# An attention and expert kernel on one core: gating placed between the leading maxima, last sums scaled by a product, experts' results added by VectorE

## The chip, the cores and the metric

The kernel runs on one core of a Trainium2 chip. The metric is the device time of one execution in microseconds (us). The engines are TensorE (PE), VectorE (DVE), ScalarE (ACT), GpSimd (POOL) and SyncE (SP), which here only issues DMAs. SBUF is on-chip memory of 128 partitions, PSUM holds eight banks that PE writes, and DRAM is reached by DMA alone.

## The reference

Tokens x (4 batches of 1024, 128 channels, float32) are normalised to xn. The result is x + attention(xn) + experts(xn).

```python
xn = _layernorm(x, axis=-1)
# attention: 16 heads of 8 channels
x = xn + pos_encoding
Q, K, V = (proj(Wq, bq), proj(Wk, bk), proj(Wv, bv))
logits = einsum('bhqd,bhkd->bhqk', Q, K) / scale * scale_matrix
out = einsum('bhqk,bhkd->bhqd', softmax(logits), V) * (1.0 + yellow * eps_adaptive)
x = x + out @ Wo.T + bo
a = (x - mean) / sqrt(var + eps_rby) * gamma_rby + ln_beta
# experts: each token goes to the best 2 of 8
probs = softmax(xn @ gate_w + gate_b)
mask = one_hot(top_k(probs, 2)).sum(axis=1) > 0
h1 = relu(einsum('th,ehf->etf', xn, w1) + b1)
f = einsum('eth,te->th', einsum('etf,efh->eth', h1, w2) + b2, mask)
```

## The kernel before

**Attention.** The work is cut into 16 units (a batch, four heads) of two windows each (512 queries): 32 windows. A window has eight steps over 128 keys. In each step PE makes four heads' logits (`logits`, L694), ACT their exponentials (L1047), and PE multiplies them with V (`product`, L705), one step behind. V has a column of ones, so bank 6 gathers, per head in a block of 32 rows, eight rows of sums and the rows of denominators. The row maxima are made two windows ahead, in 16 items a window: PE makes logits of 128 queries by 1024 keys (L659), DVE reduces them (L1306). They are negated, turned by PE (L675), copied by ACT, split by POOL into three bf16 parts (`split_max`), and SP loads these rows (`load_max`, L481) beside Q, so that the logits come out less their maximum.

**Precision.** Q and K are each split into three bf16 parts (`parts`), stored to DRAM and loaded as stacked rows `QS`, `KS` (L464, L470), unit by unit. DVE splits batch 0; for the others ACT copies and POOL subtracts.

**Experts.** The gating runs on DVE as one chain (L1244 to L1301, `route_chain`), each step waiting for the one before, with ACT's exponential and two PE products (L836, L837) inside. It gives each token two slots; POOL scatters the tokens to `slot_rows` (L1506), which a 4.6 MB `fill` has set. From window 6 to 29 (`FFN_FIRST`), three blocks of 128 slots a window run among the steps: POOL gathers weights (L1519), adds b2 and scatters results to `y_rows` (L1531). After the last one POOL adds `y_rows` to `X` with two accumulating DMAs of 2 MB (L1681).

**Front.** The tokens are normalised, turned by PE (L589), multiplied with the gate (L597) and, with positions added, with Wq, Wk, Wv (L610, L623, L637). The gating comes next, then the maxima of windows 0 and 1 with the projections of batches 2 and 3 between the items, then window 0.

**End.** For each batch, sums and denominators go to DRAM (`attn_sums`) and come back with channels on partitions; they are divided, projected (`wo`), joined with positions and normalised. For batches 0 to 2 this lies beside windows. For the last batch it comes in two halves of 512 tokens: `quotient`, `project_half`, `half_statistics`, `half_normalise`.

**Order.** All of it is written out by hand per engine; each engine and each DMA queue runs in program order, with semaphores between them.

## Time and profile before

| | us |
|---|---|
| median of 3 runs | 950.78 (950.3 to 952.18) |
| the profiled run, its own time | 950.41 |
| its span | 948.6 |
| first exponential | 138.77 |
| last product of window 31 ends | 917.8 |
| PE busy | 826.4 (87%) |
| DVE busy | 739.7 (78%) |
| ACT busy | 689.6 (73%) |
| POOL busy | 443.7 (47%) |

The span is from the first to the last instruction; the run's time has a little around it. Busy shares are means over a front, a long even middle and an end, and each of these has to be read by itself.

### The profile page before, as it was taken

The page shows a single profiled execution, that of the slowest core. Times are in us where ns is not written, and L with a number is a line of the kernel's source. Part 1 is how long each engine was busy: PE and PEld are TensorE (multiplying, and loading weights), DVE is VectorE, ACT ScalarE, POOL GpSimd, SP SyncE. Part 2 cuts the span into 40 slices and gives each one's busy share as a digit, 9 for nine tenths or more (in the row PEclk, how much of TensorE's full clock was granted, in tenths as well). Part 3 has the DMA queues.
Part 4 walks back from the last instruction along what each step waited for, and adds up shares of the span by engine and source line. Part 5 has one row for each costly group of instructions (what it writes and reads, how often), then busy time and mean ns, then how long its engine had stood idle before and what let it go on. Part 6 is the DMA issues. An engine that isn't in the chain of part 4 may idle for free.

```text
span 948.6 us, 16269 instructions
## 1 busy us (share of the span) xinstructions
PE 826.4 (87%) x5621; PEld 316.7 (33%) x5621; DVE 739.7 (78%) x849; ACT 689.6 (73%) x1491; POOL 443.7 (47%) x634
## 2 busy tenths in 40 slices
PE   1673859999999999999999999999999999999761
PEld 1551211111143433434344344433434334343111
DVE  7968888999977799687778797887777897876016
ACT  2221337888888888888888888888888887888670
POOL 4535647666244534455633535455535344464300
PEclk9765879999999999999999999999999999999785
DMA  8126534321242443334252634233333532230783
GB/s 290 65 67 192 119 91 131 90 80 58 64 143 74 129 135 116 105 96 134 64 155 70 179 97 132 74 117 111 111 97 103 166 103 90 68 114 12 98 126 107
DMA packets 69743, 103.69 MB, mean 109 GB/s; under 512 B 12654, under 2 KB 47598, under 8 KB 69534
## 3 DMA queue, kind: packets, MB, share of 16 engines
q0 software_dynamic: 22944, 55.77, 21.2%
q1 hardware_dynamic: 43914, 45.03, 16.3%
q10 hardware_dynamic: 2804, 1.85, 0.7%
q8 instruction: 46, 0.75, 0.3%
q14 instruction: 35, 0.29, 0.1%
HBM read 75.30 MB, written 31.02 MB: 112 GB/s over the span
## 4 chain that ended last, share of the span: by engine, by line
PE 33%; issue 20%; POOL 14%; DVE 11%; ACT 11%; DMA 8%; SPq 3%; ACTq 0%; POOLq 0%; DVEq 0%
PE bank L705 11%; PE bank L659 10%; ACT shared L1047 6%; PE bank L730 4%; DMA shared<-weight_rows,weight_row 4%; ACT shared L1028 4%; POOL shared L1519 3%; DVE row_max L1306 3%; PE bank L742 3%; PE bank L694 3%; POOL y_rows L1531 2%; SPq L481 2%; POOL shared L1528 1%; DMA y_rows<-shared 1%; POOL VS L1489 1%
## 5 line engine op out<-in xcount | busy, mean ns | idle before, releaser
L1306 DVE TENSOR_REDUCE row_max<-bank 128x1 f32<-128x1024 f32 x512 | 614.6, 1220 | 136.8 <-PE bank L659 132.6
L1047 ACT ACTIVATE shared<-bank 128x512 f32<-128x512 f32 x1024 | 541.5, 611 | 94.1 <-PE bank L694 88.9
L694 PE MATMUL bank<-QS,KS 51*128 51x512 bf16 x1024 | 320.7, 389 | 17.1 <-DMA QS<-max_parts 6.0
L659 PE MATMUL bank<-KS,QS 48*128 48x512 bf16 x1024 | 305.6, 388 | 29.8 <-DVE row_max L1306 18.0
L705 PE MATMUL bank<-shared,VS 128*32 128x512 f32 x2048 | 276.5, 612 | 0.7 <-ACT shared L1047 0.7
L659 PEld LDWEIGHTS bank<-KS,QS 48*128 48x128 bf16 x1024 | 60.3, 94 | 297.0 <-issue 141.8
L1489 POOL COPY VS<-V 128x32 f32<-128x32 f32 x128 | 25.9, 212 | 229.7 <-PE bank L705 229.5
L694 PEld LDWEIGHTS bank<-QS,KS 51*128 51x128 bf16 x1024 | 70.9, 94 | 94.3 <-ACT shared L1047 70.8
L1519 POOL DMA_INDIRECT shared<-weight_rows,weight_row x72 | 69.7, 968 | 45.8 <-DMA shared<-weight_rows,weight_row 31.7
L1028 ACT ACTIVATE shared<-bank,shared 128x128 f32<-128x128 f32 x288 | 82.4, 368 | 11.1 <-PE bank L730 11.1
L1531 POOL DMA_INDIRECT y_rows<-shared x72 | 73.1, 1015 | 29.7 <-POOL shared L1528 20.0
L742 PE MATMUL bank<-shared 128*128 128x128 f32 x576 | 83.2, 287 | 2.4
L730 PE MATMUL bank<-shared 128*128 128x128 f32 x576 | 83.4, 288 | 0.0
L730 PEld LDWEIGHTS bank<-shared 128*128 128x128 f32 x576 | 69.7, 191 | 28.1 <-issue 28.1
L742 PEld LDWEIGHTS bank<-shared 128*128 128x128 f32 x576 | 69.7, 191 | 21.4 <-ACT shared L1047 19.7
L1506 POOL DMA_INDIRECT slot_rows<-XN,slot x64 | 62.4, 974 | 26.3 <-issue 17.7
L705 PEld LDWEIGHTS bank<-shared,VS 128*32 128x32 f32 x2048 | 40.5, 108 | 92.6 <-issue 90.2
L1528 POOL TENSOR_TENSOR shared<-shared 128x128 f32<-128x128 f32 x72 | 32.5, 452 | 36.2 <-ACT shared L1039 35.8
L1400 DVE RECIPROCAL work<-work 128x512 f32<-128x512 f32 x2 | 6.7, 3348 | 47.2 <-DMA work<-attn_sums 47.2
L1039 ACT COPY shared<-bank 128x256 f32<-128x256 f32 x72 | 26.4, 366 | 15.2 <-PE bank L711 14.9
L589 PE MATMUL bank<-ident,XN 128*128 128x128 f32 x32 | 7.8, 423 | 24.6 <-DVE XN L1155 19.5
L919 ACT ACTIVATE q<-bank,bqk,coef 128x1024 f32<-128x1024 f32 x4 | 4.8, 1200 | 27.3 <-PE bank L610 22.9
(206 smaller groups left out, 528.9 us busy)
## 6 DMA issues: line engine op xcount, KB each, us to landing
slot_rows<-shared SPq DMA_DIRECT2D x1, 4644.0 KB, 14.3
shared<-slot_rows SPq DMA_DIRECT2D x24, 193.5 KB
attn_sums<-sums SPq DMA_DIRECT2D x128, 32.0 KB
X<-y_rows POOLq DMA_DIRECT2D x2, 2048.0 KB, 19.6
q_parts_rows<-parts SPq DMA_DIRECT2D x24, 128.0 KB
QS<-max_parts SPq DMA_DIRECT2D x192, 2.0 KB
work<-attn_sums SPq DMA_DIRECT2D x6, 512.0 KB, 5.5
KS<-k_parts_rows SPq DMA_DIRECT2D x31, 96.0 KB
```

The lines of the kernel that those rows point to most:

```text
L659: last = mm(bank[:, 2 * (i % 2) + c, :], QS[rows, q:q + P], KS[rows, k:k + CH], start=True, stop=True)
L694: mm(logits_bank(t, u, wide, steps), KS[rows, k:k + P], QS[rows, q:q + CH], start=True, stop=True).then_inc(tile_ready, 1)
L705: last = mm(bank[32 * u:32 * u + 32, 6, :], VS[:, t, u, :], probs[:, t % 2, turn_of(u), :], start=(t == 0), stop=(t == STEPS - 1))
L730: last = mm(tile_bank(n)[:, m * BLOCK:(m + 1) * BLOCK], WB[:, k, m * P:(m + 1) * P], YX[:, place(i, k, 1), BLOCK:2 * BLOCK], start=True, s ...
L742: last = mm(to[:, 0:D], HID[:, m, :], WB[:, k, F + m * D:F + (m + 1) * D], start=m == 0, stop=m == FT - 1)
L1028: last = nc.scalar.activation(HID[:, m, :], tile_bank(n)[:, m * BLOCK:(m + 1) * BLOCK], ACT.Relu, bias=WB[:, k, B1_AT + m:B1_AT + m + 1])
L1047: nc.scalar.activation(probs[:, t % 2, u, :], logits_bank(t, u, wide, steps), ACT.Exp).then_inc(tile_out, 1)
L1306: v_.tensor_reduce(row_max[:, half, n:n + 1], two_banks(2 * (i % 2)), AX_X, ALU.max).then_inc(item_read, 1)
L1506: pool.indirect_dma_start(out=slot_rows, out_offset=bass.IndirectOffsetOnAxis(ap=slot[:, s, t:t + 1], axis=0), in_=XN[:, t, :], in_offset= ...
L1519: pool.indirect_dma_start(out=WB[:, j % IN_WINDOW, :], out_offset=None, in_=weight_rows, in_offset=bass.IndirectOffsetOnAxis(ap=weight_row ...
L1528: ch.link(tt(rows, rows, WB[:, k, B2_AT:B2_AT + D], ALU.add))
L1531: pool.indirect_dma_start(out=y_rows, out_offset=bass.IndirectOffsetOnAxis(ap=XR[:, i % 4, k, D:D + 1].bitcast(U32), axis=0), in_=rows, in ...
```

## The change

**Front.** DVE normalises all batches (POOL did 1 and 2). ACT makes batch 0's bf16 copies, DVE the subtractions; SP stores each part as soon as it is made, and loads the first unit part by part, with ACT. The maxima of window 0 come before the gating; gate logits of batches 2 and 3 and the projections of batch 1 stand between their items. Two items of window 1's maxima and the projections of batch 2 lie beside the gating, and the projections of batch 3 between the remaining items. POOL splits batches 2 and 3 alone, in windows 4, 5, 7, 8 and 9, and SP stores them in windows 6 and 10. The fill is 4 rows per partition, repeated 18 times, and is stored behind the loads of unit 1.

**End.** The sums of the last unit stay in SBUF. DVE takes reciprocals of the whole block, PE moves those of the denominators to the sums' rows by a 0/1 matrix (`mover`), DVE multiplies, and PE projects them with `wo_last`, four heads' rows of `wo` at the blocks' places, adding to the projection of the other 96 channels. The first half's part of this stands inside window 31. `y_rows` is loaded plainly in two times four DMAs of 512 KB into `XN` and `V`, and DVE adds it to `X`. POOL finds the inverse roots of half 0.

```diff
-                    store_q(sp, 0)
-                    sp.wait_ge(q_stored, NC * PARTS_STORES)
-                    sp.wait_ge(k_stored, PARTS_STORES)
-                    load_unit(0, halves=(0,))
+                    for n, (q_made, k_made) in enumerate(((q_read, k_read), (q_second, k_second), (q_parts, k_parts))):
+                        sp.wait_ge(q_made, 1 if n else 2)
...
                     load_unit(1)
-                    store_parts(1)
+                    sp.wait_ge(fill_made, 1)
+                    sp.dma_start(slot_rows.rearrange("(r p n) c -> p r (n c)", p=P, n=FILL),
...
+                    store_parts(1)
                     load_max(0)
-                    store_parts(2)
                     load_max(1)
-                    store_parts(3)
                     load_unit(2)
...
+                        if w == NW - 2:
+                            sp.wait_ge(y_placed, SLOT_BLOCKS * 16)
+                            sp.wait_ge(xpb_ready, B)
+                            load_results(0)
                         load_max(w + 1)
...
+                    sp.wait_ge(sums_stored, (NW - NC) * (U * 16) + CREDIT_SUMS)
+                    sp.wait_ge(outT_ready, B - 1)
+                    for m, dst in ((1, denom), (0, numer)):
+                        sp.dma_start(dst[0:LATE_ROWS], attn_sums[m, B - 1, 0:LATE_ROWS]).then_inc(sums_in, 16)
+                    sp.wait_ge(v_staged, NU * STEPS)
+                    load_results(1)
...
+                    FIRST_AT, LAST_AT = 5, 4
+                    pe.wait_ge(xnT_ready, 3)
+                    for i in range(ITEMS):
+                        if i == 1:
+                            pe.wait_ge(v_read, 1)
+                        max_item(i, 0, 0)
+                        if i == 1:
+                            gate_logits(2)
+                        if i == 3:
+                            gate_logits(3)
+                            pe.wait_ge(late_in, 3 * 16)
+                            turned(bank[0:E, 7, 0:D], b2_in[:], ident[:]).then_inc(b2_turned, 1)
+                        project_beside(1, i - FIRST_AT)
...
+                    for i in range(2, ITEMS):
+                        max_item(i, 1, 1, turned=5)
+                        if i == 3:
+                            turn_max(0, 4)
+                        project_beside(3, i - LAST_AT)
...
+                    def behind(t):
+
+                        if t == 4:
+                            project_others(0)
+                            move_shares(0, slice(0, CH), 1)
+                        if t == 6:
+                            project_last(0, 1)
...
+                    add_results(0, range(B))
+                    other_quotients()
+                    dve.wait_ge(sums_out, NW - 1 + CREDIT_PAIR)
+                    v.reciprocal(inverse[:, 0, :], sums[:, 0, :]).then_inc(shares_ready, 1)
+                    add_results(1, range(0, 2))
+                    scale_sums(0, slice(0, CH), 1)
+                    add_results(1, range(2, B))
                     half_statistics(0)
                     half_normalise(0)
-                    quotient(1)
+                    for n, cols in enumerate(LAST_COLS):
+                        dve.wait_ge(last_sums, n + 1)
+                        v.reciprocal(inverse[:, 1, cols], sums[:, 1, cols]).then_inc(shares_ready, 1)
+                    for n, cols in enumerate(LAST_COLS):
+                        scale_sums(1, cols, 2 + n)
+                    half_result(0)
                     half_statistics(1)
                     half_normalise(1)
+                    half_result(1)
...
+                    SPLIT_PIECES = {4: (2, range(0, 4)), 5: (2, range(4, 8)), 7: (3, range(0, 2)), 8: (3, range(2, 5)), 9: (3, range(5, 8))}
```

Where the maxima start, PE's queue before has (bank holds the results; QS and KS are the split Q and K, ids after "waits" are semaphores):

```order
L637 MATMUL bank<-wv,work 128x128 x7
L836 MATMUL bank<-shared,below 128x8 [waits ranks_counted]
L837 MATMUL bank<-shared,ones 128x8
L659 MATMUL bank<-KS,QS 128x512 [waits unit_in,item_read,v_read,k_read]
L659 MATMUL bank<-KS,QS 128x512
L659 MATMUL bank<-KS,QS 128x512 [waits item_read]
```

In the kernel after the change, PE's queue has at the first maxima:

```order
L655 MATMUL bank<-ident,XN 128x128 x7
L726 MATMUL bank<-KS,QS 128x512 [waits item_read,unit_in,xnT_ready]
L726 MATMUL bank<-KS,QS 128x512
L726 MATMUL bank<-KS,QS 128x512 [waits item_read,v_read]
L726 MATMUL bank<-KS,QS 128x512
L663 MATMUL bank<-gw,work 128x8 [waits xnT_ready]
L663 MATMUL bank<-gw,work 128x8 x7
L726 MATMUL bank<-KS,QS 128x512 [waits item_read]
```

The maxima no longer stand behind the two products of the gating (which wait for `ranks_counted`), but behind the last turn of tokens, with the gate's products behind the second item.

SP's queue at the end of the windows, before (the sums go out, the maxima's rows come in, then sums out and in again):

```order
L491 DMA attn_sums<-sums 2x8x512 x3
L481 DMA QS<-max_parts 1x8x128 [waits max_in,maxT_parts]
L481 DMA QS<-max_parts 1x8x128 x5
L491 DMA attn_sums<-sums 2x8x512 [waits sums_stored,sums_out]
L491 DMA attn_sums<-sums 2x8x512 x3
L562 DMA work<-attn_sums 128x512 [waits sums_stored]
```

And SP's queue there after the change:

```order
L525 DMA attn_sums<-sums 2x8x512 x3
L546 DMA XN<-y_rows 128x8x128 [waits xpb_ready,y_placed]
L546 DMA XN<-y_rows 128x8x128 x3
L515 DMA QS<-max_parts 1x8x128 [waits max_in,maxT_parts]
L515 DMA QS<-max_parts 1x8x128 x5
L628 DMA work<-attn_sums 96x1024 [waits outT_ready,sums_stored]
L628 DMA work<-attn_sums 96x1024
```

The four loads of experts' results now stand on SP's queue ahead of the last maxima's rows, and the last two stores of sums are gone.

PE's queue inside window 31, after the change (before there were only logits and products here):

```order
L772 MATMUL bank<-shared,VS 32x512 x3
L955 MATMUL bank<-wo,work 128x128 [waits maxT_ready,outT_ready]
L955 MATMUL bank<-wo,work 128x128 x3
L963 MATMUL bank<-k32,below 128x512 [waits shares_ready]
L761 MATMUL bank<-QS,KS 128x512 [waits tile_out] x4
```

The steps 5 to 7 of window 31 now stand behind a wait for DVE's quotients and reciprocal.

## Rows read from the trace of the kernel before

**Rows 1.** The page's 40 slices of the span, busy tenths of PE.
```profile
PE   1673859999999999999999999999999999999761
```

**Rows 2.** Stretches: length; busy us of PE, PEld, DVE, ACT, POOL; clock, DMA share, GB/s.
```profile
40.00:60.00 20.00, 17.31 (x82) 16.75 (x80) 14.20 (x19) 4.32 (x4) 8.92 (x4) 0.50 0.33 99
...
110.00:133.20 23.20, 14.85 (x49) 4.47 (x49) 19.88 (x19) 3.02 (x4) 9.33 (x13) 0.76 0.50 111
...
183.40:204.10 20.70, 19.52 (x131) 3.94 (x130) 19.06 (x18) 17.32 (x36) 16.34 (x25) 1.00 0.33 97
265.00:290.03 25.03, 24.47 (x182) 9.81 (x181) 19.48 (x18) 21.39 (x50) 12.46 (x16) 1.00 0.42 131
```

**Rows 3.** Timeline of PE, front: start us, us, engine, line, op, count, idle before.
```profile
45.64 3.42 PE L597 MATMUL bank<-gw,work 128*128 128x8 f32 x16
...
60.74 3.50 PE L610 MATMUL bank<-work,wq 128*128 128x512 f32 x4
64.08 1.88 PE L623 MATMUL bank<-work,wk 128*128 128x512 f32 x4
...
88.90 2.16 PE L659 MATMUL bank<-KS,QS 48*128 48x512 bf16 x4 [6.45 <-DVE row_max L1306]
```

**Rows 4.** Timeline of DVE, front.
```profile
34.07 2.80 DVE L1170 TENSOR_TENSOR q<-q,parts 128x1024 f32<-128x1024 f32 x1
...
44.35 1.23 DVE L1170 TENSOR_TENSOR k<-k,parts 128x1024 f32<-128x1024 f32 x1
...
60.76 0.42 DVE L1244 TENSOR_TENSOR shared<-bank,gb_row 128x256 f32<-128x256 f32 x1 [6.42 <-PE bank L597]
...
61.67 1.76 DVE L1247 TENSOR_TENSOR shared<-shared,few 128x256 f32<-128x256 f32 x1
...
70.70 7.21 DVE L1273 TENSOR_TENSOR shared<-shared 128x256 f32<-128x256 f32 x4
...
87.62 4.70 DVE L1306 TENSOR_REDUCE row_max<-bank 128x1 f32<-128x1024 f32 x4
94.06 13.94 DVE L1306 TENSOR_REDUCE row_max<-bank 128x1 f32<-128x1024 f32 x12 [1.74 <-PE bank L659]
...
118.10 10.42 DVE L1306 TENSOR_REDUCE row_max<-bank 128x1 f32<-128x1024 f32 x9 [3.23 <-PE bank L659]
```

**Rows 5.** Timeline of ACT, first exponentials.
```profile
138.77 3.03 ACT L1047 ACTIVATE shared<-bank 128x512 f32<-128x512 f32 x6
```

**Rows 6.** Timeline of SP, issues of DMAs in the front.
```profile
86.37 18.66 SPq L527 DMA_DIRECT2D weight_rows<-in_w  x4
...
117.75 8.14 SPq L481 DMA_DIRECT2D QS<-max_parts  x6
```

**Rows 7.** Timeline of SP, issue of the last maxima's rows.
```profile
885.54 9.66 SPq L481 DMA_DIRECT2D QS<-max_parts  x6
```

**Rows 8.** Timeline of PE, end.
```profile
899.13 1.04 PE L694 MATMUL bank<-QS,KS 51*128 51x512 bf16 x4 [5.99 <-DMA QS<-max_parts]
...
916.76 1.06 PE L705 MATMUL bank<-shared,VS 128*32 128x512 f32 x8 [0.67 <-ACT shared L1047]
924.86 2.08 PE L885 MATMUL bank<-wo,work 128*128 128x128 f32 x8 [7.04 <-DVE work L1401]
```

**Rows 9.** Timeline of DVE, end.
```profile
920.73 3.35 DVE L1400 RECIPROCAL work<-work 128x512 f32<-128x512 f32 x1 [47.15 <-DMA work<-attn_sums]
...
945.32 0.69 DVE L1432 TENSOR_TENSOR work<-work,X 128x512 f32<-128x512 f32 x1
```

**Rows 10.** DMA issues: out<-in, queue, count, KB each, median us to landing.
```profile
slot_rows<-shared SPq DMA_DIRECT2D x1, 4644.0 KB, 14.3
...
X<-in_x SPq DMA_DIRECT2D x3, 512.0 KB, 8.8
```

**Rows 11.** Timeline of POOL, first and last of 13 root operations of batch 1.
```profile
632.93 0.20 POOL L1571 TENSOR_SCALAR r<-v 128x8 int32<-128x8 int32 x1
...
636.33 0.20 POOL L1576 TENSOR_TENSOR r<-r,s 128x8 f32<-128x8 f32 x1
```

More of the change, by code:

```diff
@@ L168, in build @@
         k_stored = sem("k_stored")
+        q_part_stored = [sem(f"q_part_stored{n}") for n in range(PARTS)]
+        k_part_stored = [sem(f"k_part_stored{n}") for n in range(PARTS)]
         fill_set = sem("fill_set")
@@ L216, in build @@
         result_out = sem("result_out")
+        last_cleared = sem("last_cleared")
+        last_rows_in = sem("last_rows_in")
+        last_sums = sem("last_sums")
+        y_in = [sem(f"y_in{s}") for s in range(2)]
+        x_added = sem("x_added")
+        shares_ready = sem("shares_ready")
+        shares_moved = sem("shares_moved")
+        last_ready = sem("last_ready")
         def two_banks(i):
@@ L368, in build @@
             XR = share(1).rearrange("p (i t c) -> p i t c", i=4, c=D + 1)
+            fill = share(1)[:, 0:FILL * (D + 1)].rearrange("p (n c) -> p n c", c=D + 1)
             WB = share(2).rearrange("p (i c) -> p i c", i=IN_WINDOW)
@@ L757, in project, with pair @@
                         last.then_inc(proj_ready, 1)
-                    def pair(w, at, steps=(), after=(), i=None, ahead=True, items=True, turn=True, tail_of=None):
+                    def pair(w, at, steps=(), after=(), i=None, ahead=True, items=True, turn=True, tail_of=None, behind=None):
                         ahead_at = (at + LEAD) % (2 * RING)
@@ L800, in pair @@
                             last_product(t)
+                            if behind is not None:
+                                behind(t)
                     def window(w, tail_of=None):
@@ L877, in _, with project_others @@
                     assert banks_back(steps_of(NW - LEAD - 1)) == 2
[L878 to L883 removed]
+                    def project_others(h):
+                        pe.wait_ge(outT_ready, B)
+                        pe.wait_ge(maxT_ready, NW - 1 + CREDIT_TURNED)
                         for t in range(HT):
[L885 to L887 removed]
+                            mm(bank[:, 2 + h, t * P:(t + 1) * P], outT[0:LATE_ROWS, (h * HT + t) * P:(h * HT + t + 1) * P],
+                               wo[0:LATE_ROWS, :], start=t == 0, stop=False)
@@ new lines, in move_shares, with project_last @@
+                    def move_shares(h, cols, n):
+                        pe.wait_ge(shares_ready, n)
+                        if h:
+                            pe.wait_ge(last_ready, 1)
+                        mm(bank[:, MOVED_TO[n - 1], cols], mover[:], inverse[:, h, cols], start=True, stop=True).then_inc(shares_moved, 1)
+                    def project_last(h, n):
+                        pe.wait_ge(last_ready, n)
+                        pe.wait_ge(last_rows_in, U * 16)
+                        for t in range(HT):
+                            last = mm(bank[:, 2 + h, t * P:(t + 1) * P], scaled[:, h, t * P:(t + 1) * P], wo_last[:],
+                                      start=False, stop=t == HT - 1)
+                        last.then_inc(proj_ready, 1)
@@ L889, in _ @@
+                    def behind(t):
[4 more added lines that the diff above has]
+                            project_last(0, 1)
+                    pair(NW - 2, (NW - 2) % (2 * RING), after=steps_of(NW - 3), items=False)
+                    pair(NW - 1, (NW - 1) % (2 * RING), items=False, turn=False, behind=behind)
                     product(NW - 1, STEPS - 1, ())
-                    project_half(0)
@@ L996, in _ @@
                     second_k(1)
+                    act.wait_ge(prob_in, 1)
+                    nc.scalar.activation(gate(2), gate(1), ACT.Exp).then_inc(prob_exp, 1)
                     def take_turned(v):
@@ new lines, in _ @@
+                    ch.link(v_.tensor_tensor(first, cum, route[:, 3], ALU.subtract))
+                    ch.link(v_.scalar_tensor_tensor(first, first, float(BLOCK), bank[:, 6, SUMS_AT:SUMS_AT + E], ALU.mult, ALU.add))
+                    ch.link(v_.tensor_tensor(gate(7), counted_of(1), over_tiles(first), ALU.add))
+                    for s in range(2):
+                        ch.link(v_.tensor_tensor(gate(4), gate(5 + s), gate(7), ALU.mult))
+                        ch.link(v_.tensor_reduce(few[:, 6 + s], gate(4), AX_X, ALU.add))
+                        ch.done(v_.tensor_scalar(slot[:, s, :], few[:, 6 + s], -1.0, None, ALU.add))
@@ L1433, in half_normalise, with add_results @@
                                         ALU.add).then_inc(result_ready, 1)
-                    quotient(0)
+                    def add_results(s, batches):
+                        dve.wait_ge(y_in[s], B * 16)
+                        for b in batches:
+                            xt = batch_of(X, b)
+                            last = v.tensor_tensor(xt, xt, batch_of(V, b) if s else channels(b), ALU.add)
+                            if s and b < LAST:
+                                last.then_inc(x_added, 1)
+                            else:
+                                ch.done(last)
+                        if s == 0 or LAST in batches:
+                            ch.settle()
```

523 lines of the change are left out of this document (266 added, 257 removed).

## The prediction

> **What bounds the kernel now.** I read the page's slices first [rows 1]: PE is full from the fifth slice to the 37th, and not at either end. Then the stretches [rows 2]: windows without experts take 20.6 us (16 row maxima of 1.2 us on DVE nearly fill them), windows with experts 25.03 us (PE busy 24.47), both at the full clock. The change leaves these streams alone, so its worth lies in the two ends. I take those from the timelines of each engine, from who waited for whom, and from the order of instructions.
>
> At the front the first exponential starts at 138.77 [rows 5]. Ahead of it stand, one after the other on DVE: the preparation up to the gating's first operation at 60.76, the gating to 87.6, the maxima of window 0 to 108.0 [rows 4], those of window 1 to 133.2 [rows 2], and 5.6 us in which ACT splits the last batch's Q and K. At the end PE waits 5.99 us for the last maxima's rows and runs window 31 from 899.13 to 917.8 [rows 8]. Then come 30.8 us of DRAM round trips and DVE work. The span is 948.6; the profiled run itself took 950.41, 1.8 more, and the median is 950.78, another 0.4.
>
> **The start of the first maxima.** DVE's split of Q and K ran beside POOL's normalisations, and a 1.23 us subtraction took 2.80 [rows 4]. Now POOL does nothing there, and ACT makes the copies (about 1.04 each). DVE has two subtractions for the rests, the roots (1.3), and two for the third parts, gated by ACT until about 38.9. Three normalisations of two 1.23 us passes and one read of V follow (8.7): 47.5. PE turns batches 2 and 3 in 1.94 us each; the first maxima start at about **51.4**. Their operands are not late: the parts are stored one by one as they are made, the last at about 40, and loads of 3 to 6 us follow, so about 47. The wait on `v_read` before item 1 is over by then.
>
> **The first maxima.** Before they took 20.4 us: 16 reductions of 1.16 and one bubble, three quarters of them in one unbroken run [rows 4]. Now PE puts between them what used to stand ahead: two batches of gate logits (3.42 each), the turn of b2 (0.4), and Q, K and V of batch 1. An item is 1.04 us at 1.2 GHz (88.90: four matmuls, two items, in 2.16) and half at 2.4 GHz; half a Q projection 1.75 cold, half of K about 1.0 hot [rows 3]. From 40 to 60 us PE was busy for 17.3 of 20 us with such gate logits and turns, and the granted clock was 0.50 [rows 2]; it rose in the Q projection at 60.74. So I take 1.2 GHz until 4 or 5 us into the first dense stretch. PE: items 0 and 1 to 53.5, gate logits to 57.0, items 2 and 3 to 59.1, gate logits and b2 to 62.9, items 4 and 5, Q, item 6, Q to 69, item 7, a wait of 0.7 for ACT's read of Q, then K and V halves, one behind each item to 77. DVE starves in all of that. It ends at about **83.3**, 32 us instead of 20.4. The bounds: 18.6 if PE hid everything, 36 if all of it ran cold.
>
> Here the Trainium skill would give another number. Its page "TensorE: Matmul & The Clock Gate", Part 1, has the array at full clock once it has been kept busy; by it the logits and items above would run hot, some 6 us less. The row of 40 to 60 us does not bear that out for this kind of work.
>
> **The gating.** Before, 60.76 to 87.6 is 26.8 us. POOL's Q and K splitting lay beside it: five additions of 0.42 us took 7.21 for four (1.80 each) and as much or more for the fifth [rows 4]. POOL now splits batch 1 during the first maxima, so these cost 0.46 each: 7.1 us less. One subtraction more, which took 1.76 beside POOL's addition of positions, loses 1.3, and the 1.2 us read of V moves ahead. In come 0.85 us of memsets and token numbers that ran in a wait before, and 1.1 us in which PE's two sums are awaited. That makes about **19.2** (18.5 to 21). With negation and V in front (1.5) it ends at 104.0, and one more read of V at 105.2.
>
> **The second maxima.** 16 reductions 18.6, a read of V 1.2, and bubbles. Before there was one bubble, 3.23 us behind the turn of the maxima, then nine reductions in 10.42 without any, since a projection half stood behind every second item [rows 4]. Now one stands behind every item from 4 to 9, from a cold clock: 1.5 + 1.9 + 1.1 + 3 x 0.5, about 6. So 26, and they end at **131.2** against 133.2. ACT's split of the last batches is gone from the front (it goes to POOL, in windows 4, 5, 7, 8 and 9), so exponentials start 0 to 1 us later instead of 5.6, at a hot clock. Before, the cold clock stretched window 0: its last maximum came 24 us behind the first exponential, where 20 is the pace. Window 1 then starts at 152.3 instead of 162.8. **Front: -10.5**, from -4 (first maxima 36, gating 21) to -17 (clock hot early).
>
> **The queue beside it.** SP stores the fill (4.6 MB) only behind the second unit, at about 57, then the weights. The fill had landed in 14.3 us; four of the weights' issues alone held SP 18.66 us, and six small loads behind them took 8.14 us, twice their usual time [rows 6, 10]. So fill to 71, weights to 96 at SP and to about 115 on the engines, the parts of batch 1 behind, and the rows of maximum 0 land at about 123. They are wanted at 130. Hidden, 7 us to spare. Each microsecond beyond that is one on the time.
>
> **The middle.** The 16 splitting operations on POOL cost 2.1 to 2.4 each by their like, at most 8 to 9 us a window. POOL's busy share is 12.46 of 25.03 us [rows 2], and it already carried 8 us extra in the windows of roots and normalisation with no change in their length. A row maximum reads PSUM and kept 1.16 beside POOL's operations. I take 0, bounds -1 and +4.
>
> **The end.** Before, POOL's accumulating load of 2 MB and the six loads of the last maxima ran together: SP needed 9.66 us for six issues and PE waited 5.99 [rows 7, 8]. Now POOL splits the maxima 3 us earlier, but four plain loads of 512 KB stand ahead of those six on SP's own queue, from 880.5. Such loads landed 8.8 us after issue in the front [rows 10], and SP stalled behind them. So the 2 MB land at about 891 and the maxima's rows at 894.5: window 31 starts at 894.8, **4.3 earlier** (bounds: 892.3, the end of window 30, and 899).
>
> In window 31, PE now waits behind step 4 for DVE. DVE: four additions of 1.23 to 896, sums loaded at 897.5, two quotients at 3.35 [rows 9] + 0.69 to 905.6, a reciprocal 3.35 to 909.0. PE is there at 906 and goes on at 910: **+4** with the two small products, and the last product ends at 919.5 instead of 917.8. DVE has then half 0 up to its variances at 918.1. POOL's 13 root operations at 0.28 us [rows 11] give 921.9, normalisation 923.4, two reciprocals of 256 columns 1.68 each 926.8, product and scaling 928.2, projection 2.08 (as L885 [rows 8]) 930.3, addition and statistics 2.3, roots 1.5, four fused passes and two more 2.2: 936.2. From the last DVE result to the end it was 2.6 (946.0 to 948.6 [rows 9]): **938.8**. So the end gives **-9.8**: of the 30.8 us behind the last product 19.3 are left, since the sums of the last heads make no trip through DRAM, POOL finds the roots of half 0, and the 3.35 us reciprocals of the other heads lie inside window 31. Bounds -5 (window 31 starts at 898, waits of 6) and -13.
>
> By the same skill's "DMA: Bandwidth & Descriptors", Queues, rings and completion order, an engine takes turns between queues and works through one ring in order. By it the maxima's rows get no turn before the 2 MB have been read; the sum above already has them last, while with turns as before they would be in time for 892.3.
>
> **Sum.** 948.6 - 10.5 - 9.8 = 928.3 on the trace; + 1.8 + 0.4 = **930.5**.
>
> **Rivals.** (a) The clock rises in the first gate logits and turns: PE hides more, first maxima 26 us: 930.5 - 6 = 924.5. For it: those logits now alternate with 512-column matmuls. Against it: 0.50 for 20 us. 0.2. (b) The interleaving costs all it saves, the first maxima take 36, the gating 21, and the end gives only 5: 930.5 + 6.5 + 4.8, about 941. The waits of PE in window 31 cool the clock and lengthen both. 0.15. (c) Slower: SP's queue. Fill and weights stand ahead of the first maxima's rows, which PE needs for window 0. From 110 to 133, behind the weights' last issue, the DMA engines were still half busy [rows 2]. If the backlog is such that the rows land behind 131, each microsecond counts; from 151 on the change is slower than before, and at 155 it is 955. 0.05. (d) The change does not do what it says, the tail's products arriving no earlier than the DRAM trips: front alone, 940. 0.05. The forecast: 0.55.
>
> The range holds (a) to (b): **920 to 941**. A measurement here tells about 0.2% (2 us) from no change. Faster 0.93, within 0.2% 0.02, slower 0.05.
>
> **What would show it.** First maximum near 51, 16th near 83, last gating operation near 104, first exponential near 131, with no wait of PE for maxima's rows before window 0. Windows with experts still 25.03. PE's wait ahead of window 31 at 2 to 3 us, one inside it of about 4, last product to end 19 us apart. It would be wrong if PE's clock is 1.0 in the first maxima, if DVE's five additions still take 1.8, if windows 7 to 9 lengthen, or if the first exponential waits for a DMA.

## The result, and the profile after

| | time, us | ratio to before | 95% interval |
|---|---|---|---|
| forecast | 930.5 (920 to 941) | | |
| changed kernel, 6 runs | 941.38 (938.89 to 945.29) | 0.9895 | 0.988 to 0.9911 |
| the same again, 6 runs | 939.83 (936.23 to 943.19) | 0.9885 | 0.9861 to 0.991 |

The changed kernel is faster by 1.1%, where 2.1% was forecast. The time of the first series lies just outside the range, on the slow side. The profiled run took 942.13 us with a span of 940.3, which is 8.3 less than the 948.6 of the kernel before.

I compared the two traces at one instruction that both have once a window, DVE's negation of the maxima (line 1312 before, 1331 after). The difference, after minus before, tells where time went: +2.9 at the end of the second maxima (133.17 became 136.07), -1.94 one window later and through the next four, -2.23 at 261.46, +1.09 from the negation at 290.30 on (289.21 before), +1.28 at the last one (874.68 against 873.40). From there to the end the kernel before needed 75.2 us and the changed one 65.6. So **the front gave 1.9 of the 10.5 us forecast, the middle lost 3.2 instead of nothing, and the end gave 9.6 of 9.8**; -1.9 + 3.2 - 9.6 is the -8.3 of the spans.

The front first: timeline of DVE, to be read beside [rows 4] (start, duration, engine, line, what, count, idle before it and who ended the idle).

```profile
50.22 4.78 DVE L1325 TENSOR_REDUCE row_max<-bank 128x1 f32<-128x1024 f32 x4 [4.44 <-PE bank L726]
...
82.79 0.18 DVE L1331 TENSOR_SCALAR neg_max<-row_max 128x16 f32<-128x16 f32 x1
...
93.43 1.80 DVE L1427 TENSOR_TENSOR shared<-shared 128x256 f32<-128x256 f32 x4
...
102.72 1.22 DVE L1247 TENSOR_TENSOR V<-bank,bv_row 128x1024 f32<-128x1024 f32 x1
103.86 4.76 DVE L1325 TENSOR_REDUCE row_max<-bank 128x1 f32<-128x1024 f32 x4
110.14 1.23 DVE L1325 TENSOR_REDUCE row_max<-bank 128x1 f32<-128x1024 f32 x1 [1.52 <-PE bank L726]
113.10 1.23 DVE L1325 TENSOR_REDUCE row_max<-bank 128x1 f32<-128x1024 f32 x1 [1.74 <-PE bank L726]
...
127.94 4.71 DVE L1325 TENSOR_REDUCE row_max<-bank 128x1 f32<-128x1024 f32 x4 [1.74 <-PE bank L726]
132.56 1.21 DVE L1247 TENSOR_TENSOR V<-bank,bv_row 128x1024 f32<-128x1024 f32 x1
133.69 2.35 DVE L1325 TENSOR_REDUCE row_max<-bank 128x1 f32<-128x1024 f32 x2
136.07 0.17 DVE L1331 TENSOR_SCALAR neg_max<-row_max 128x16 f32<-128x16 f32 x1
```

Up to 103.86 every step ends about where it was forecast: the maxima of window 0 end at 82.79 (83.3), the four additions cost 1.80 together instead of 7.21, the gating ends at 102.8 (104.0) and the read of V behind it at 103.9 (105.2). Then the second maxima take 32.2 us to 136.07, where 26 were forecast. DVE takes a maximum of 1.23 and then waits 1.74 for PE, six times. The same stretch on PE:

```profile
109.07 1.03 PE L726 MATMUL bank<-KS,QS 48*128 48x512 bf16 x2
110.03 2.07 PE L674 MATMUL bank<-work,wq 128*128 128x512 f32 x2
112.03 1.03 PE L726 MATMUL bank<-KS,QS 48*128 48x512 bf16 x2
...
124.86 2.07 PE L704 MATMUL bank<-wv,work 128*128 128x128 f32 x8
126.87 1.04 PE L726 MATMUL bank<-KS,QS 48*128 48x512 bf16 x4
```

An item and half a projection, 2.97 us, over and over. The first exponentials on ACT, beside [rows 5], come at 135.85 where 131.2 was forecast:

```profile
135.85 2.06 ACT L1139 ACTIVATE shared<-bank 128x512 f32<-128x512 f32 x4 [13.64 <-PE bank L761]
```

And the stretches (length; busy us of PE, PEld, DVE, ACT, POOL; clock, DMA share, GB/s), beside [rows 2]:

```profile
102.70:136.10 33.40, 26.35 (x59) 7.56 (x59) 21.34 (x20) 2.82 (x4) 20.37 (x24) 0.50 0.25 78
110.00:125.00 15.00, 15.00 (x28) 4.55 (x27) 6.16 (x6) 2.32 (x2) 12.32 (x13) 0.50 0.14 44
183.40:204.10 20.70, 19.59 (x133) 3.96 (x134) 19.10 (x18) 17.31 (x35) 16.25 (x24) 1.00 0.33 92
265.00:290.03 25.03, 24.65 (x176) 9.28 (x175) 17.95 (x15) 20.58 (x47) 12.96 (x19) 0.94 0.53 163
290.03:315.06 25.03, 24.47 (x184) 9.82 (x180) 19.48 (x18) 21.39 (x49) 12.72 (x18) 1.00 0.36 116
```

From 110 to 125 PE is busy for 15.00 of 15 us at a granted clock of 0.50, which is 1.2 GHz. Other windows are as before (20.6 and 25.03), but not the one around 264. There the timelines of PE and POOL show:

```profile
253.16 1.03 POOL L1620 CAST parts<-k 128x1024 bf16<-128x1024 f32 x1
254.27 2.13 POOL L1622 TENSOR_TENSOR k<-k,parts 128x1024 f32<-128x1024 f32 x1
256.46 1.04 POOL L1624 CAST parts<-k 128x1024 bf16<-128x1024 f32 x1
257.58 2.13 POOL L1626 TENSOR_TENSOR parts<-k,parts 128x1024 bf16<-128x1024 f32 x1
259.86 1.00 POOL L1664 DMA_INDIRECT shared<-weight_rows,weight_row  x1 [0.15 <-issue]
...
264.08 1.75 PE L797 MATMUL bank<-shared 128*128 128x128 f32 x8 [2.10 <-DMA shared<-weight_rows,weight_row]
```

In window 5 POOL gathers the first experts' weights for window 6. The four pieces of batch 2's K now stand ahead of that gather; it left at 255.30 before and leaves at 259.86 now, 4.6 us later, although the windows run 1.9 earlier. PE then waits 2.10 us for the weights.

The end, engine by engine, beside [rows 7 to 9]:

```profile
882.01 4.06 SPq L546 DMA_DIRECT2D XN<-y_rows  x4
886.17 5.08 SPq L515 DMA_DIRECT2D QS<-max_parts  x6
...
892.84 0.61 PE L761 MATMUL bank<-QS,KS 51*128 51x512 bf16 x4 [1.11 <-DMA QS<-max_parts]
905.19 1.26 PE L955 MATMUL bank<-wo,work 96*128 96x128 f32 x8 [1.99 <-DVE work L1495]
908.45 2.07 PE L963 MATMUL bank<-k,below 128*128 128x512 f32 x2 [2.00 <-DVE k L1559]
...
918.46 1.07 PE L772 MATMUL bank<-shared,VS 128*32 128x512 f32 x8 [1.09 <-ACT shared L1139]
...
929.43 2.07 PE L970 MATMUL bank<-ones,q 128*128 128x128 f32 x8 [0.51 <-DVE q L1503]
```

PE's wait for the last maxima's rows is 1.11 instead of 5.99, two waits of 2.0 inside window 31 take its place (the forecast had 4 in one), and behind the last product come 20.8 us. DVE could start on the first 2 MB of results at 891.75, and the maxima's rows released PE at 892.84, where the forecast had 891 and 894.5.

### The profile page after: what moved, and what is told of

It reads as the page before. It is cut to its first block, busy times and chain, and to the rows that moved or that the text cites. A ratio compares the mean times of both kernels' runs of the same rounds, so it can differ in the third digit from the quotient of the medians.

```text
span 940.3 us, 16349 instructions
## 1 busy us (share of the span) xinstructions
PE 847.4 (90%) x5643; PEld 321.5 (34%) x5643; DVE 735.6 (78%) x862; ACT 685.9 (73%) x1487; POOL 429.4 (46%) x653
## 3 DMA queue, kind: packets, MB, share of 16 engines
q1 hardware_dynamic: 54436, 49.57, 18.6%
## 4 chain that ended last, share of the span: by engine, by line
PE 47%; ACT 21%; issue 10%; POOL 10%; DVE 9%; DMA 1%; SPq 1%; ACTq 0%; POOLq 0%; DVEq 0%
PE bank L772 12%; PE bank L726 12%; ACT shared L1139 12%; PE bank L797 8%; ACT shared L1120 7%; PE bank L809 5%; POOL slot_rows L1651 5%; PE bank L761 2%; DVE row_max L1325 2%; PE bank L674 1%; PE bank L688 1%; PE bank L663 1%; PE bank L704 1%; PE bank L655 1%; DVE work L1494 1%
## 5 line engine op out<-in xcount | busy, mean ns | idle before, releaser
L1139 ACT ACTIVATE shared<-bank 128x512 f32<-128x512 f32 x1024 | 541.7, 611 | 109.1 <-PE bank L761 104.0
L726 PE MATMUL bank<-KS,QS 48*128 48x512 bf16 x1024 | 313.4, 397 | 25.1 <-DVE row_max L1325 15.2
L1634 POOL COPY VS<-V 128x32 f32<-128x32 f32 x128 | 25.1, 210 | 206.8 <-PE bank L772 206.5
L761 PEld LDWEIGHTS bank<-QS,KS 51*128 51x128 bf16 x1024 | 70.9, 93 | 82.2 <-ACT shared L1139 64.5
L1651 POOL DMA_INDIRECT slot_rows<-XN,slot x64 | 62.4, 975 | 43.2 <-DVE weight_row L1454 24.9
L797 PEld LDWEIGHTS bank<-shared 128*128 128x128 f32 x576 | 70.2, 192 | 30.2 <-issue 30.2
L1592 POOL TENSOR_TENSOR work<-work 128x1024 f32<-128x1024 f32 x3 | 7.0, 2344 | 49.5 <-PE bank L663 49.5
L655 PE MATMUL bank<-ident,XN 128*128 128x128 f32 x32 | 7.4, 417 | 23.4 <-DVE XN L1241 23.4
L1338 DVE RECIPROCAL work<-work 128x128 f32<-128x128 f32 x24 | 22.6, 943 | 0.0
## 6 DMA issues: line engine op xcount, KB each, us to landing
slot_rows<-shared SPq DMA_DIRECT2D x1, 4644.0 KB, 15.6
```

The source lines that it names most:

```text
L726: last = mm(bank[:, 2 * (i % 2) + c, :], QS[rows, q:q + P], KS[rows, k:k + CH], start=True, stop=True)
L761: mm(logits_bank(t, u, wide, steps), KS[rows, k:k + P], QS[rows, q:q + CH], start=True, stop=True).then_inc(tile_ready, 1)
L797: last = mm(tile_bank(n)[:, m * BLOCK:(m + 1) * BLOCK], WB[:, k, m * P:(m + 1) * P], YX[:, place(i, k, 1), BLOCK:2 * BLOCK], start=True, s ...
L1139: nc.scalar.activation(probs[:, t % 2, u, :], logits_bank(t, u, wide, steps), ACT.Exp).then_inc(tile_out, 1)
L1651: pool.indirect_dma_start(out=slot_rows, out_offset=bass.IndirectOffsetOnAxis(ap=slot[:, s, t:t + 1], axis=0), in_=XN[:, t, :], in_offset= ...
```

## The experiments

Two theories, one for the front and one for the middle. **T1**: the second maxima lose 6 us, and the reason lies in PE's slow clock and in the pieces of projection behind every item. **T2**: window 6 loses 3 us to POOL's order in window 5. All ratios below are to the kernel before on the same chip.

**Window 6 (e1).** All of batch 2's splitting in window 4:

```diff
-SPLIT_PIECES = {4: (2, range(0, 4)), 5: (2, range(4, 8)),
+SPLIT_PIECES = {4: (2, range(0, 8)),
```

> All eight pieces of batch 2's splitting on POOL stand in window 4 and none in window 5. Theory T2 (window 6 starts about 3 us late because POOL copies four pieces of K, 253.2 to 259.7, before it gathers the first experts' weights at 259.86, so that PE waits for them at 264.1): the gather is back near 255, no wait for the weights on PE's first hidden product, window 6 as long as the windows behind it, and the whole about 3.0 us shorter, 938.4 against 941.4 (0.990 to 0.986 of the kernel before). Rival T2b (the 3 us come from the clock, which fell to half for 3.4 us there, whatever POOL does): window 6 stays 28 us and the time within 0.5 us of 941.4. Rival T2c (eight pieces take POOL too long for window 4, and the wait only moves one window forward): no gain either, with a stretched window 5.

937.52 us, 0.9872 (0.9852 to 0.9892). Its DVE negations lie 0.5 us ahead of the changed kernel's up to window 5 and 3.9 ahead behind window 6, so window 6 is 3.3 shorter. POOL gathers at 252.85, PE has no wait for weights, and the clock stays at 1.0:

```profile
252.85 1.00 POOL L1664 DMA_INDIRECT shared<-weight_rows,weight_row  x1 [0.16 <-issue]
```

T2 holds; nothing showed in window 4, although POOL has 12.7 us of splitting there. T2b and T2c fall.

**The second maxima, first look (e2).** Batch 3's pieces behind every second item (DVE's read of batch 3's V moves behind the last item with them, as it does in e8, e10 and e12):

```diff
-project_beside(3, i - LAST_AT)
+if (i - LAST_AT) % 2 == 0:
+    project_beside(3, (i - LAST_AT) // 2)
```

> Batch 3's eight pieces of projection stand behind every second item of the second maxima in place of each of the first eight; nothing else is changed. If the slow clock in the second maxima hangs on the placing of the pieces behind the items (the granted clock rose to 1.0 at 118.9 in the kernel before, which had no pieces between its items), some of the items between run with a fast PE, DVE sets the pace of 2.36 us an item, and the second maxima shrink from 32.2 to 26 to 28 us: about -5 us, 936. If the clock stays at 0.50 all the way, the work of PE is the same and only DVE's waits are spread otherwise: 0 to -1.5 us, 940 to 941.4.

936.08 us, 0.985 (0.9831 to 0.9869), and the second maxima end 7.7 us earlier. Their length I read from the start of DVE's read of batch 2's V to the negation: 24.4 us against 33.35. The granted clock rose at 115.9, in the middle of them. That fits the first branch and leaves open how much is the clock and how much the placing. Two details of the expectation are not so: there are six pieces, which stood behind items 4 to 9, and the kernel before did have pieces in its second maxima, one behind every second item, as the prediction says.

**All of batch 3's projections in the gating (e3)**, where PE waits for DVE. All 16 items of the second maxima (the expectation says twelve) then stand together, with nothing between. Banks and waits are changed to fit, and only the order on PE is shown:

```diff
-for i in range(2):
-    max_item(i, 1, 1)
-for n in range(2 * NC):
+for n in range(3 * NC):
     project_beside(2, n)
 ...
+for n in range(3 * NC):
+    project_beside(3, n)
```

> All of batch 3's projections are made while DVE does the gating and PE has nothing else, and the second maxima are twelve items with nothing between. Theory T1 (the front lost 6 us of its gain since at a granted clock of 0.50 PE needs 2.97 us for an item with half a projection, where DVE needs 1.2 to 2.4): the second maxima become bound by DVE, about 12 x 1.19 x ... = 21 to 24 us against 32.2, whatever the clock is; the first exponential comes 8 to 11 us earlier, about 126; the whole 8 to 11 us shorter, 930 to 933. Rival T1b (the time of the second maxima is not PE's: the last maxima rows or the exponentials' inputs end later anyway, or the rows of the maxima and the split of V make window 0 wait): the second maxima end earlier but window 0 starts no more than 3 us earlier, 938 to 941.

935.83 us, 0.9847 (0.9831 to 0.9863). The second maxima take 23.4 us, and from 115 to 125, where the clock was 0.50, PE was busy for 8.86 of 10 us and DVE for all 10.00: they are bound by DVE even at the slow clock.

```profile
115.00:125.00 10.00, 8.86 (x18) 1.03 (x16) 10.00 (x9) 0.00 (x0) 8.28 (x8) 0.50 0.11 35
```

T1 holds, T1b does not: 8.4 us earlier at the end of the second maxima, 8.3 one window on. The whole gave 4 to 6, not 8 to 11: the end took 68.8 us instead of 65.6, and its profile shows the clock at 0.50 for 10 us at its start (below).

**Both edits (e4):** the diffs of e1 and e3 together.

> Both edits together: batch 3's projections in the gating's time, and no splitting in window 5. If the two costs are separate, their gains add: -3 and -8 to -11 against 941.4, that is 927 to 930, 0.974 to 0.978 of the kernel before. If the window 6 stall is hidden behind something else once the front is shorter, it equals the run with the projections moved alone.

930.15 us, 0.9779 (0.9764 to 0.9794). In the traces the gains add: -10.5 before window 6 (e3 had -8.3; 1.1 of the rest lies in the first maxima, which were not touched), -13.8 behind it. The time came out at the upper end of the expectation; the profiled run's end, 68.6 us, again has the clock at 0.50 for 10 us.

**The end alone (e5)**, with the front and the middle of the kernel before. The edit, cut short, on the kernel before:

```diff
+load_results(0)            # SP, window 30, ahead of load_max
...
-project_half(0)
-project_half(1)
+project_others(1)
+for n, cols in enumerate(LAST_COLS):
+    move_shares(1, cols, 2 + n)
+project_last(1, 1 + len(LAST_COLS))
```

> The kernel before with only the change's end (the last heads' sums scaled through the matrix, the experts' results loaded plainly and added by DVE); its front and its middle are as before. If the end is worth what the profile of the changed kernel showed (75.2 us from the last maxima to the end became 65.6), the time is 9.6 us below the kernel before: 0.990. Rival: part of those 9.6 is the clock. In the profiles of the kernel before and of the three versions with an earlier front the granted clock fell to 0.5 for 6.8 to 10.2 us just behind the last maxima, in that of the changed kernel it did not, and the end of the three was 68.5 us and not 65.6: then the new end alone gives 6.7 us, 0.993, with the clock falling there, and 9.6 without.

943.0 us, 0.9914 (0.9901 to 0.9928), so 7.4 us, and 7.5 in the profile (last negation 873.41, span 941.1). Neither number of the expectation: the clock did not fall behind the last maxima but at 894.5, for 6.8 us, inside window 31. Its rows on PE and SP:

```profile
880.72 5.60 SPq L528 DMA_DIRECT2D XN<-y_rows  x4
886.42 5.06 SPq L497 DMA_DIRECT2D QS<-max_parts  x6
...
892.85 0.61 PE L724 MATMUL bank<-QS,KS 51*128 51x512 bf16 x4 [2.38 <-DMA QS<-max_parts]
```

Counted from the last negation, SP issues the maxima's rows 1.5 us later than in the changed kernel (its four loads of results held it for 5.60 us, not 4.06), PE waits 2.38 us and not 1.11, and then the clock falls. The changed kernel's profile, with no fall before 906, shows this end in a favourable case.

**The first maxima (e6).** The same spacing for batch 1's pieces, on the changed kernel:

```diff
-project_beside(1, i - FIRST_AT)
+if (i - FIRST_AT) % 2 == 0:
+    project_beside(1, (i - FIRST_AT) // 2)
```

> The changed kernel with batch 1's six pieces of projection behind every second item of the first maxima (5, 7, ... 15) in place of items 5 to 10; nothing else. The first maxima took 33.2 us with the granted clock at 0.50. If the placing warms the clock as it did in the second maxima (e2: 24.5 for 32.2), they shrink to about 27 and the time by up to 6 us, 934 to 936 on the chip where the kernel before is 950.3. If the clock stays at 0.50, PE's and DVE's work is the same: 0 to -1, 939 to 941.

938.58 us, 0.9877 (0.9856 to 0.9897). The first maxima end 7.2 us earlier (first reduction at 50.44, negation at 75.63), so the first branch holds for them. The clock was 0.50 from 60 to 70 all the same, where pieces and items already ran closer, and rose at 70.2. But the second maxima, still dense, took 33.35 us again and the gating 1.6 more, so the whole lies between the two branches of the expectation.

**That and e4 together (e7):**

> The best version so far (batch 3's projections in the gating's time, no splitting in window 5: 0.978) with batch 1's pieces behind every second item of the first maxima as well. If that warms the clock in the first maxima: 3 to 6 us less, 924 to 927. If not: 930, as without it.

**921.16 us, 0.9705 (0.9681 to 0.9728)**, below the 924 to 927 expected and the best version: 2.9% below the kernel before and some 2% below the changed one. First maxima 25.1, second 22.6, window 6 without a wait. Against e4 its last negation lies 6.7 us earlier, and its end is 3.3 us shorter, as the clock fell for 10 us in e4's end and not in this one.

**Dense, two items later (e8):**

```diff
-FIRST_AT, LAST_AT = 5, 4
+FIRST_AT, LAST_AT = 5, 6
```

> The changed kernel with batch 3's six pieces behind items 6 to 11 of the second maxima in place of 4 to 9, still one behind each item: the same dense pattern, two items later. If the dense run of items with pieces is what keeps the clock at 0.50, the second maxima stay at 31 to 32 us and the time within 1 us of the changed kernel. If the clock's state there is set by where the pieces fall in time, they may take anything between 25 and 32 us, and the time falls by up to 6.

942.3 us, 0.9892 (0.9865 to 0.992): no change, 33.3 us of second maxima and the same 1.74 us waits.

**A warm start (e9).** Three matmuls that nobody reads, in PE's 6.1 us wait behind batch 2's V:

```diff
+pe.wait_ge(b2_ready, 1)
+for n in range(3):
+    mm(bank[:, 7, :], wq[:], xpT(3)[:, 0:CH], start=True, stop=True)
```

> The changed kernel with three matmuls of 512 f32 columns added on PE behind batch 2's V projection, at 99.1, where PE then waits 6.1 us for DVE; their result is read by nobody. At a granted clock of 0.50 they take 6.2 us, at 1.0 3.1, so they hide in the wait. If the slow clock of the second maxima comes from PE's idleness in the gating just ahead of them, it is 1.0 when they start and the second maxima shrink from 32.2 towards 26: up to 6 us less. If the clock there is decided by the items with pieces themselves, PE does 6 us more work in the wait and nothing else changes: within 1 us of the changed kernel.

943.61 us, 0.9919 (0.9904 to 0.9933), no gain, and 2 to 4 us above the changed kernel where 1 was expected. The granted clock was 1.0 from 102.6 to 109.5, and then 0.50 for 37.5 us. It fell just ahead of the dense items, which start at 110.48; among the first four items PE still waits for DVE three times (2.06, 0.45 and 1.75 us). So the run does not show dense items that start warm; it shows that a warm clock 5 us into the second maxima does not last, and that the dense items do not bring it back.

**Spaced everywhere, nothing moved (e10):** the diffs of e1, e2 and e6 together.

> The changed kernel with three edits: batch 1's and batch 3's pieces of projection each behind every second item, and no splitting on POOL in window 5. No projection is moved into the gating. From the single edits: first maxima 7.2 us shorter (e6), second maxima 7.7 shorter (e2), window 6 3.3 shorter (e1), which would add to 18 us in a profile where the clock rises in both maxima: about 922 to 926 against 940. If the clock rises in one of them only, as where e6 gained 7.2 in the first and gave 1.2 back in the second: 928 to 932.

926.97 us, 0.9755 (0.9741 to 0.9768), between the two ranges of the expectation. This profile separates the two causes, since the clock stayed at 0.50 from 97.3 to 121.2, until DVE's last wait was over: the second maxima took 27.8 us, 5.5 less than the dense ones at that same clock. DVE waits 6.7 us in all:

```profile
104.92 1.23 DVE L1327 TENSOR_REDUCE row_max<-bank 128x1 f32<-128x1024 f32 x1 [1.52 <-PE bank L726]
107.88 2.35 DVE L1327 TENSOR_REDUCE row_max<-bank 128x1 f32<-128x1024 f32 x2 [1.74 <-PE bank L726]
110.86 2.36 DVE L1327 TENSOR_REDUCE row_max<-bank 128x1 f32<-128x1024 f32 x2 [0.62 <-PE bank L726]
114.33 2.35 DVE L1327 TENSOR_REDUCE row_max<-bank 128x1 f32<-128x1024 f32 x2 [1.12 <-PE bank L726]
117.30 2.35 DVE L1327 TENSOR_REDUCE row_max<-bank 128x1 f32<-128x1024 f32 x2 [0.62 <-PE bank L726]
120.78 3.49 DVE L1327 TENSOR_REDUCE row_max<-bank 128x1 f32<-128x1024 f32 x3 [1.12 <-PE bank L726]
```

And PE:

```profile
104.81 2.07 PE L674 MATMUL bank<-work,wq 128*128 128x512 f32 x2
106.82 1.04 PE L726 MATMUL bank<-KS,QS 48*128 48x512 bf16 x4
107.78 2.07 PE L674 MATMUL bank<-work,wq 128*128 128x512 f32 x2
```

Four matmuls, two items, in 1.04 us; in the changed kernel one item, two matmuls, takes 1.03. Single records show it too: two of the four start at 106.82 and two at 107.22, each pair 7 ns apart. Neighbouring items have their operands in rows 0 to 47 and in rows 64 to 111 (`h * HB`), and PE runs them together. A piece that uses all 128 rows between every two items takes that away.

**The changed kernel again (e11)**, with no edit:

> The changed kernel itself, beside the other two on one chip. Its earlier times ran from 938.89 to 945.29 with mean granted clocks of 0.942 to 0.926. If it is the clock in the front that moves them, the times again fall as the mean clock rises, about 4 us for each 0.01, around a median of 940 to 941.5, and the profile shows 32 us of second maxima at 0.50 whenever its time lies above 940.

939.83 us, as in the table. The fastest two of the six had a mean clock of 0.938 and 0.940, the slowest two 0.928 and 0.924; the profile, of a 940.04 us run, again has 33.3 us of dense maxima.

**Testing the overlap with a third pattern (e12)**, three whole pieces:

```diff
-project_beside(3, i - LAST_AT)
+if i in (5, 9, 13):
+    for n in range((i - 5) // 2, (i - 5) // 2 + 2):
+        project_beside(3, n)
```

> The changed kernel with batch 3's projections as three whole pieces (both halves of Q behind item 5 of the second maxima, of K behind item 9, of V behind item 13) in place of six halves behind items 4 to 9. Theory: in the traces two neighbouring items run on PE at the same time (126.87: four matmuls in 1.04 us at 0.50, where one item alone, two matmuls, takes 1.03), since their operands lie in rows 0 to 47 and 64 to 111; a piece between them takes that away. At 0.50 each group of four items then takes a whole piece 4.1, the pair behind it 1.0 and two items at DVE's pace 2.4, in all 7.5 us, against 6.5 with a half behind every second item (e10) and 8.3 with one behind each of two items: second maxima, from the start of batch 2's read of V to the negation, 30 to 31 us at a cold clock, between the 33.35 of the changed kernel and the 27.8 of e10, and the time 2 to 3 us below the changed kernel's. Rival: only the clock counts and neighbours save nothing on PE, as PE's work is the same: 33 us at a cold clock.

936.76 us, 0.9856 (0.9839 to 0.9872), 30.7 us of second maxima. DVE:

```profile
109.83 2.36 DVE L1327 TENSOR_REDUCE row_max<-bank 128x1 f32<-128x1024 f32 x2 [1.51 <-PE bank L726]
114.44 4.62 DVE L1327 TENSOR_REDUCE row_max<-bank 128x1 f32<-128x1024 f32 x4 [2.25 <-PE bank L726]
121.58 4.70 DVE L1327 TENSOR_REDUCE row_max<-bank 128x1 f32<-128x1024 f32 x4 [2.53 <-PE bank L726]
129.73 2.36 DVE L1327 TENSOR_REDUCE row_max<-bank 128x1 f32<-128x1024 f32 x2 [3.45 <-PE bank L726]
```

Groups of four items follow at 7.1 and 8.2 us, around the 7.5 expected, though the clock was not cold throughout (0.78 from 115 to 125). The rival's 33 is out by more than two. Part of the 2.6 us gained is clock, by an estimate from its rows at most 1.2 us: two pairs took 0.61 and not 1.04, and the piece of K 3.41 where that of Q took 3.73.

| pieces of batch 3 | profiles | second maxima, us | clock there |
|---|---|---|---|
| one behind every item | changed kernel twice, e1, e6, e8, e9 | 33.2 to 33.4 | 0.50 (e9: 1.0 in the first 5 us) |
| whole pieces | e12 | 30.7 | mixed |
| behind every second item | e10 | 27.8 | 0.50 to 121.2 |
| behind every second item | e2 | 24.4 | 1.0 from 115.9 |
| behind every second item | kernel before, e5 | 24.1, 24.2 | mixed, 0.77 and 0.79 in the mean |
| none | e3, e4, e7 | 23.4, 22.6, 22.6 | 0.50 mostly |

The placing goes with the clock too. In the first maxima it rose between 68.7 and 70.2 in the three profiles with spaced pieces (e6, e7, e10), and in none of the nine with a piece behind every item before those maxima were over. In the second maxima it rose in e2 and e10 while they ran, and in no dense one. Why, and why at 115.9 in one and 121.2 in the other with the same order on PE, no run shows.

And the end, from the last negation to the end of the span:

| clock behind the last maxima | profiles | end, us |
|---|---|---|
| stays at 1.0 | changed kernel 65.6; e1 65.8, e7 65.3, e10 64.5, e11 65.1, e12 66.2 | 64.5 to 66.2 |
| 0.50 for 6.8 us | e6 66.8, e8 66.7 | 66.7, 66.8 |
| 0.50 for 10.2 us | e2 68.5, e3 68.8, e4 68.6, e9 68.8 | 68.5 to 68.8 |
| 0.50 for 6.8 us, 21 us later | e5 | 67.7 |
| kernel before: 0.50 for 6.8 us at 876.4 and at 896.8 | | 75.2 |

All versions with the new end have one more fall that begins 30 to 36 us behind the last negation and lasts 6.8 us (in e10 3.4), and all profiles end at 0.50.

## Why the prediction was right and wrong

**Right: the start and length of the first maxima.** 49.6 for 51.4, 82.8 for 83.3. The step had named DVE as starved and PE as the bound. Its parts were off both ways. Up to the turn of b2 PE needed 7.7 us for 11.5: the clock was at 1.0 from 49.3 to 52.8, with 1.95 us for the first gate logits, and neighbouring items ran together. The pieces of batch 1 and their items then took 18.5 for 14.1, since the clock that was to rise there stayed at 0.50 until 93.7.

```profile
50.12 1.95 PE L663 MATMUL bank<-gw,work 128*128 128x8 f32 x16
...
53.49 3.58 PE L663 MATMUL bank<-gw,work 128*128 128x8 f32 x16
```

So the step was right as a total, by errors that cancelled, which is luck. The sign that it named for being wrong, a clock of 1.0 in the first maxima, did come, for 3.4 us; rival (a)'s 6 us did not.

**Right: the gating.** 20.0 us from the end of the first maxima to its last operation, V's read in it, for 20.7. Freed of POOL beside it, an addition took 0.45 us instead of 1.80.

**Wrong: the second maxima.** The step "1.5 + 1.9 + 1.1 + 3 x 0.5, about 6. So 26" failed. The bubbles were 1.52 and six of 1.74, 12 in all: the first two as forecast, the later ones 1.74 where the sum has 1.1 and 0.5, and one more than it counts. The prediction had written down the reason for the kernel before, nine reductions without a bubble "since a projection half stood behind every second item", and then let the clock make up for the difference. It did not see that the placing itself has a price on PE (5.5 us at the same clock, e10), and it took a dense PE for one whose clock rises. Two rows of the kernel before bear on this. The first has two items together in 1.04 us, at a granted clock of 0.50, where the forecast took 1.04 for each from 2.16 for two. The second has the nine reductions at a clock of 1.0, so they did not show what placing gives at 0.50, which in e10 still left waits of 0.62 to 1.12:

```profile
92.99 1.04 PE L659 MATMUL bank<-KS,QS 48*128 48x512 bf16 x4
...
118.70:128.80 10.10, 7.76 (x35) 2.93 (x34) 10.04 (x10) 0.00 (x0) 3.05 (x4) 1.00 0.41 90
```

The 0.5 us for dense items at a clock of 1.0 was in no profile and stays open. By the Trainium skill's page "TensorE: Matmul & The Clock Gate", Part 1, the array is at full clock once it has been kept busy. The trace disagrees for this work, and the measurement decides: PE was busy for 15.00 of 15 us from 110 to 125, at 0.50.

**Wrong: window 0 at a hot clock.** The clock was 0.50 until 144.9. The second maxima ended 4.9 us behind the forecast, and window 0's maxima took 22.3 us more (136.07 to 158.36), where the forecast's -10.5 needs 18.6 and the later pace is 20.6. That is the -1.9 instead of -10.5: 4.9 and 3.7. From the first exponential to the copy of its sums window 0 takes 23.6 to 24.9 us in all fourteen profiles, so no version had it at a hot clock. (The prediction's 24 us are the way from the first exponential to that of window 1, 138.77 to 162.81; the last maximum came 21.5 behind.) This is rival (b)'s mechanism, in the second maxima in place of the first; its 36 and 21 us for the earlier parts did not come. By its own terms rival (b) ends at 941.8, above the range that was to hold it.

**Hidden, as forecast: SP's queue.** The fill left at 56.24 and landed in 15.6 us, four of the weights' issues held SP 23.07 us, and PE waited for no maxima's rows before window 0.

**Wrong: the middle.** "I take 0, bounds -1 and +4" held in windows 7 to 9 and failed in one place, +3.3 in window 6, which leaves the middle inside the bounds and not at the 0 of the sum. POOL's time was there, its order was not: the splitting cost nothing in any window except where it stood ahead of a gather. I had counted POOL's busy time and not named what is queued behind it.

**Right in the profile, in part by luck: the end.** -9.6 for -9.8, and again errors cancel. Window 31 begins 18.2 us behind the last negation where I had 21.4. It then takes 26.7 us for 24.7, though the two waits for DVE inside it were 4.0 for 4, and from the last product to the end it took 20.8 us for 19.3. Alone the end measures 7.4, and in the table above it gives from 6.4 to 10.7 against 75.2, by whether the clock falls in it. The forecast had no term for that.

## What to carry to other kernels

Before putting small work between matmuls to fill time, look whether the neighbours run together (four matmuls in a timeline row in the time of two), and place the filler behind pairs: the same six pieces cost DVE 12.0 us of waiting behind every item and 6.7 behind every second one, both at 0.50. When work is moved to an engine with time to spare, go through its instruction order and ask of each DMA that it issues who waits for it; busy shares don't show that. And take no gain from a hotter clock in a forecast unless a row shows that very mix of work at that clock.

## What the runs showed of the hardware

- Two bf16 matmuls of 512 columns with operands in rows 0 to 47 and 64 to 111 of PE ran at the same time: two items in 1.04 us at 0.50, one alone in 1.03. The two matmuls of one item, which use the same rows, start 0.40 us apart, those of neighbouring items 7 ns.
- An addition of 256 f32 columns on DVE took 1.80 us with POOL's splitting beside it and 0.45 with POOL idle.
- PE at 100% busy did not raise the granted clock: 15.00 of 15 us at 0.50 with items and f32 projections in turns, and after a clock of 1.0 up to 1 us ahead of this work (e9) it stayed at 0.50 for 37.5 us.
- The granted clock also falls for 6.8 or 10.2 us behind the last maxima, where PE goes on with exponentials' logits and products alone, in seven of fourteen profiles, the kernel before's among them. Why in some and not in others was not settled; ends without and with the longer fall differ by about 3 us.
